# Four graph layers on one core: edge mask, third normalisation, opening and last stores in another order

## The chip, the cores and the metric

One NeuronCore of one Trainium2 chip. The metric is the device time of one execution in microseconds (us); less is better. In the rows PE is TensorE's matmul, PEld its weight load, DVE is VectorE, ACT is ScalarE, POOL is GpSimd and SP is SyncE; a name with a q behind it (SPq) is the engine's queue, which issues DMAs.

## The reference, cut to what matters

x is 384 x 1024 in fp32. Each of four stages is `x = x + stage(relu(layernorm(x)))`; edges are 6144 pairs (src, dst) with a type and a weight.

```python
def _L0_gnn_ref(x, edge_index, edge_type, ...):          # stage 1
    q = x @ wq.T + bq; k = x @ wk.T + bk; v = x @ wv.T + bv
    q2, k2, v2 = (q @ wiq.T + biq), (k @ wik.T + bik), (v @ wiv.T + biv)   # 16 heads of 64
    mask = full((N, N), -inf).at[src, dst].set(softplus(edge_type_weights)[edge_type - 1])
    # the diagonal, where no edge fell on it, is softplus(edge_type_weights)[3]
    attn = softmax(einsum('hnd,hmd->hnm', q2, k2) / 8 + mask)
    return einsum('hnm,hmd->hnd', attn, v2) @ wo.T + bo
stage 2: relu(A(h @ W1) + b1), then A(. @ W2) + b2       # A: scaled sum over edges and self loops
stage 3: relu(h @ Wself0 + mean(h) @ Wneigh0 + b0), then the same with Wself1, Wneigh1, b1
stage 4: h @ W.T + bias, W[row, col] += edge_weight over the edges (row, col) = (src, dst)
```

## The kernel before

The 384 rows of x are NT = 3 tiles of 128 rows, the 1024 columns KT = 8 tiles of 128. Each fp32 operand of a matmul is split into a rounded part and its rest ("hi", "lo"), and a product is three matmuls (`mm3`, lines 1294 to 1296). ScalarE writes each hi, VectorE the matching lo. Weights come in units of 128 x 1024 through a ring of four buffers (`raw`): SyncE loads a unit as four DMAs (`load_turned`), VectorE transposes its 32 x 32 blocks into PSUM (`flip`, line 868), ScalarE rounds it (`hi_of_unit`, 590), VectorE takes the rest (`lo_of_unit`, 877), TensorE multiplies. Every engine has its program written out in order, and semaphores couple them.

**Opening.** SyncE issues the three tiles of x, the four edge arrays, and then the first four weight units. VectorE takes mean and variance of each tile; ScalarE normalises tiles 0 and 1 (line 606), VectorE tile 2 (904). TensorE's `turn` transposes the normalised tiles, column tile k by column tile k, three row tiles for each k; five PSUM banks (`TURN_BANKS`) take turns. `turn_hi` (636) and `turn_lo` (924) split them. After column tile 2 TensorE transposes the biases and edge arrays (`small`, 1313 to 1320), ScalarE copies them out (656, 657), and TensorE waits for these copies (`small_read`) before the first unit.

**Edge tables.** GpSimd clears three tables in HBM (`clear`, 439), builds codes of the edges (464 to 474, behind `small_read`), and adds the 48 groups of 128 edges by indirect DMAs (487). It then reads the tables back: three DMAs for a row tile and a table, the first table plain (503), the other two with an adding DMA (500), each waiting for the one before it on the same tile. Row tiles 0 and 1 go first for all three tables, then row tile 2. After this GpSimd builds, for each row tile, the diagonal part of the mask (508, 509), scales the softplus values (512, 513), and puts the mask together (521 to 527): a chain of ten operations on 128 x 384 values, each waiting for the last. VectorE's `kinds` (980) has masked the type bits of a tile, at units 2, 4 and 7 of layer 4 (`TAKE_AT`), where ScalarE copies the other two fields (675, 676).

**Scores.** In the last quarter of layer 5 TensorE computes the scores of the first heads between value blocks: (0,0) and (0,1), a value block (24 matmuls), (0,2) and (1,0), a second value block, (1,1) and (1,2), then the first transposes of probabilities (1410). VectorE's `mask_block` (996) adds the mask and takes the maximum, and frees the PSUM banks of the scores; it waits for all three row tiles of the mask (line 1094). Attention over 16 heads follows, with ScalarE, VectorE, GpSimd and TensorE coupled head by head.

**Third normalisation.** Before stage 3, ScalarE normalises tiles 0 and 1, VectorE tile 2 in one operation (904). TensorE transposes (`turn_second`, 1630), the split of the transposed values goes first (`turn_hi`, `turn_lo`: eight pieces each), and then that of the untransposed ones in six halves (`norms_hi` 629, `norms_lo` 910). TensorE multiplies a weight unit, then the adjacency (`aggregate`, 1543), which waits for three of the six halves.

**End.** The last stage needs 384 of the 1024 output columns; GpSimd adds the bias to both parts of x (573), SyncE stores 640 right and 384 left columns of each row tile.

## Time and profile before

| | us |
|---|---|
| median of 3 runs (lowest, highest) | 609.64 (609.46, 610.67) |
| the profiled execution, its own time | 615.38 |
| span of its instructions in the profile | 613.5 |
| TensorE busy | 584.6 |
| VectorE, ScalarE, GpSimd busy | 404.5, 271.2, 224.9 |
| mean granted clock of TensorE | 0.993 |

The span goes from the first to the last instruction of the profiled execution; all rows come from that one execution. A matmul is counted busy until its modelled end, so TensorE's busy time holds some waiting that is not visible as idle time; how often it truly waits is to be seen in its idle times. The granted clock is 1.00 at 2.4 GHz and 0.50 at 1.2 GHz.

### The profile page before, as it was taken

To read this page: it belongs to the slowest core of one execution; us is meant where nothing else is said; L and a number is where in the kernel's file an instruction comes from. 1 tells how busy PE (TensorE), PEld (TensorE's weight loads), DVE (VectorE), ACT (ScalarE), POOL (GpSimd) and SP (SyncE) were. 2 spreads that over 40 slices of the span, in tenths; PEclk is the share of its full clock that TensorE was granted. 3 is DMA by queue.
4 is the path that set the end of the run, shared out by engine and by line. 5 is a ranking of instruction groups with operands and counts; after the bars stand their busy time and mean duration, and the time that the engine had idled before them with its cause. 6 is when DMAs were issued, how large, how long until landed. Compare 5 with 4: busy or idle time off the path is not lost.

```text
span 613.5 us, 9472 instructions
## 1 busy us (share of the span) xinstructions
PE 584.6 (95%) x3486; PEld 543.0 (88%) x3486; DVE 404.5 (66%) x754; ACT 271.2 (44%) x452; POOL 224.9 (37%) x256
## 2 busy tenths in 40 slices
PE   3999999999999969999999999999979999999995
PEld 3999999999999958778999999888779999888885
DVE  6999986766776737998887644432786332525454
ACT  5422244333353427999335644422354333424211
POOL 6957888876359994666101000000020000000013
PEclk9999999999999998999999999999999999999999
DMA  9997575679995645002347344544152344553002
GB/s 238 291 337 144 106 139 119 124 178 233 242 201 137 106 77 104 2 1 35 74 107 164 103 112 154 173 127 136 37 103 75 109 125 138 158 177 113 1 22 81
DMA packets 109228, 78.24 MB, mean 128 GB/s; under 512 B 46713, under 2 KB 101860, under 8 KB 109184
## 3 DMA queue, kind: packets, MB, share of 16 engines
q1 hardware_dynamic: 95872, 62.21, 37.9%
q0 software_dynamic: 13104, 15.42, 13.8%
q8 instruction: 26, 0.43, 0.3%
q14 instruction: 18, 0.15, 0.1%
q10 hardware_dynamic: 208, 0.03, 0.0%
HBM read 70.68 MB, written 6.96 MB: 127 GB/s over the span
## 4 chain that ended last, share of the span: by engine, by line
PE 48%; DMA 16%; POOL 16%; DVE 8%; issue 6%; ACT 4%; SPq 1%; POOLq 0%; DVEq 0%; ACTq 0%
PE ps L1294 14%; PE ps L1296 14%; PE ps L1295 14%; DMA cells<-rows,place 8%; POOL cells L487 4%; DMA cells_own<-cells 3%; POOL tmp L523 3%; DMA tmp<-cells 3%; POOL cells L439 2%; DMA cells<-d_act 2%; ACT b_hi L710 2%; DVE b_lo L1008 2%; POOL tmp L524 1%; PE ps L1543 1%; PE ps L1558 1%
## 5 line engine op out<-in xcount | busy, mean ns | idle before, releaser
L1294 PE MATMUL ps<-a_hi,ring_hi 128*128 128x384 f32 (+1 forms) x352 | 118.6, 337 | 0.9 <-DVE a_lo L924 0.5
L1296 PE MATMUL ps<-a_lo,ring_hi 128*128 128x384 f32 (+1 forms) x352 | 117.8, 335 | 0.0
L1295 PE MATMUL ps<-a_hi,ring_lo 128*128 128x384 f32 (+1 forms) x352 | 117.8, 335 | 0.0
L875 DVE TENSOR_TENSOR ring_lo<-raw,ring_hi 128x1024 fp32r<-128x1024 f32 (+2 forms) x56 | 67.3, 1219 | 54.6 <-ACT ring_hi L585 54.4
L487 POOL DMA_INDIRECT cells<-rows,place x48 | 74.5, 1552 | 23.9 <-issue 11.3
L585 ACT ACTIVATE ring_hi<-raw 128x1024 fp32r<-128x1024 f32 (+2 forms) x56 | 57.5, 1047 | 57.7 <-PE ps L1296 57.7
L868 DVE STREAM_TRANSPOSE ps<-raw 128x1024 f32<-128x1024 f32 x56 | 70.0, 1251 | 1.1 <-DMA raw<-in_L_gnn_wq_dram 0.9
L877 DVE TENSOR_TENSOR ring_lo<-ps,ring_hi 128x1024 fp32r<-128x1024 f32 x56 | 67.4, 1205 | 4.4 <-ACT ring_hi L590 4.2
L1294 PEld LDWEIGHTS ps<-a_hi,ring_hi 128*128 128x128 f32 (+1 forms) x352 | 65.9, 187 | 1.6 <-DVE ring_lo L877 0.7
L1295 PE MATMUL ps<-ring_hi,d_act 128*128 128x512 f32 (+2 forms) x172 | 66.2, 385 | 0.0
L1295 PEld LDWEIGHTS ps<-a_hi,ring_lo 128*128 128x128 f32 (+1 forms) x352 | 65.9, 187 | 0.1
L1296 PEld LDWEIGHTS ps<-a_lo,ring_hi 128*128 128x128 f32 (+1 forms) x352 | 65.9, 187 | 0.1
L1294 PE MATMUL ps<-b_hi,ring_hi 128*128 128x384 f32 x192 | 64.8, 338 | 0.0
L1296 PE MATMUL ps<-b_lo,ring_hi 128*128 128x384 f32 x192 | 64.2, 335 | 0.0
L1295 PE MATMUL ps<-b_hi,ring_lo 128*128 128x384 f32 x192 | 64.2, 334 | 0.0
L590 ACT ACTIVATE ring_hi<-ps 128x1024 fp32r<-128x1024 f32 x56 | 56.9, 1021 | 15.2 <-DVE ps L868 12.1
L573 POOL TENSOR_TENSOR x_sb<-x_sb,mask 128x384 f32<-128x384 f32 (+1 forms) x6 | 7.6, 1286 | 149.4 <-ACT tmp L842 146.0
L1294 PE MATMUL ps<-ring_hi,c_act 128*128 128x256 f32 (+2 forms) x168 | 55.7, 332 | 0.0
L1296 PE MATMUL ps<-ring_lo,c_act 128*128 128x256 f32 (+2 forms) x168 | 55.2, 329 | 0.0
L567 POOL TENSOR_TENSOR adj<-adj,ident 128x128 fp32r<-128x128 f32 x3 | 1.3, 448 | 111.7 <-PE ps L1613 111.7
L690 ACT ACTIVATE b_hi<-ps,bias 128x384 fp32r<-128x384 f32 (+1 forms) x24 | 13.9, 581 | 57.0 <-PE ps L1296 57.0
L785 ACT ACTIVATE tmp<-ps,bias 128x384 f32<-128x384 f32 (+1 forms) x20 | 11.6, 581 | 61.3 <-PE ps L1296 61.3
(245 smaller groups left out, 1284.8 us busy)
## 6 DMA issues: line engine op xcount, KB each, us to landing
raw<-in_L_gnn_W_dram SPq DMA_DIRECT2D x22, 512.0 KB, 3.7
raw<-in_L_gnn_W_self_dram SPq DMA_DIRECT2D x16, 512.0 KB, 4.4
raw<-in_L_gnn_W_neigh_dram SPq DMA_DIRECT2D x16, 512.0 KB, 4.0
cells<-d_act POOLq DMA_DIRECT2D x24, 192.0 KB, 7.5
raw<-in_L_gnn_wq_dram SPq DMA_DIRECT2D x32, 128.0 KB, 5.7
raw<-in_L_gnn_wiq_dram SPq DMA_DIRECT2D x32, 128.0 KB, 7.4
raw<-in_L_gnn_wk_dram SPq DMA_DIRECT2D x32, 128.0 KB, 2.8
raw<-in_L_gnn_wik_dram SPq DMA_DIRECT2D x32, 128.0 KB, 2.9
```

Source lines behind the costliest of these rows:

```text
L439: eng.dma_start(table[:, m], as32(blank[:, m])).then_inc(blanked[c], 16)
L487: eng.indirect_dma_start(cells[c][:, :], bass.IndirectOffsetOnAxis(place[:, g:g + 1], 0), rows[:, g, :], None, bounds_check=N * N + P - 1, ...
L523: link(eng.tensor_scalar(t3, kind, float(c << 23), sp[:, 3, c - 1:c], ALU.is_equal, ALU.mult))
L585: eng.activation(d, r, ACT.Copy).then_inc(w_hi, 1)
L590: eng.activation(ring_hi[:, s, :], flipped(s if bank is None else bank), ACT.Copy).then_inc(w_hi, 1)
L690: eng.activation(LAYER_OUT[L][0][:, bass.ds(o, 1), :], src_, ACT.Identity, bias=bias[:, row]).then_inc(acc_hi, 1)
L868: eng.transpose(to, raw[:, s, :].rearrange("p (b k r) -> p k b r", b=QUADS, r=QW)).then_inc(turned_up, 1)
L875: eng.tensor_tensor(d, r, as32(h), ALU.subtract).then_inc(w_lo, 1)
L877: eng.tensor_tensor(ring_lo[:, s, :], flipped(s if bank is None else bank), as32(ring_hi[:, s, :]), ALU.subtract).then_inc(w_lo, 1)
L1294: eng.matmul(out_, l[0], r[0], start=first, stop=False)
L1295: eng.matmul(out_, l[1], r[0], start=False, stop=False)
L1296: return eng.matmul(out_, l[0], r[1], start=False, stop=last)
```

## The change

1. Mask: GpSimd no longer waits between the reads of row tile 2. It issues the first of them, scales the softplus values, builds the three diagonal parts, issues the second read, and issues the third after the first pair of operations of row tile 0. The first of the ten operations of each row tile moves to VectorE, into `kinds`, with buffers of its own (`kind_0`).
2. Third normalisation: VectorE normalises tile 2 in two halves; TensorE's transposes of column tiles 0 to 3 wait for the first alone. The six halves of the untransposed split come in another order, two on ScalarE and one on VectorE ahead of the transposed ones.
3. Opening: the first weight unit is loaded ahead of the edge arrays. `turn` transposes five column tiles of row tile 0 as soon as that is normalised, then five of row tile 1, then row tile 2. `small` comes after the first unit's matmuls, into bank 6, and its copies after the second unit's rounding; TensorE's wait for them moves to the first `keys`.
4. End: GpSimd adds the bias to the right part of the last row tile ahead of the left part, without waiting for its normalisation; SyncE stores it ahead of the left part of row tile 1.

```diff
-        mask_tmp = [tmp[:, 2 * CELL * N:2 * CELL * N + N], tmp[:, 2 * CELL * N + N:2 * CELL * N + 2 * N],
-                    cells_own[:, CELL * N:CELL * N + N]]
+        kind_0 = [tmp[:, 2 * CELL * N:2 * CELL * N + N], cells_own[:, CELL * N:CELL * N + N], row_isd[:, :]]
+        mask_tmp = tmp[:, 2 * CELL * N + N:2 * CELL * N + 2 * N]
...
-        def wait_normed(eng, n, t):
+        def wait_normed(eng, n, t, half=HALF - 1):
             if t < NORM_ACT[n]:
                 eng.wait_ge(normed_act, sum(NORM_ACT[:n]) + t + 1)
             else:
-                eng.wait_ge(normed_dve, n * NT - sum(NORM_ACT[:n + 1]) + t + 1)
+                eng.wait_ge(normed_dve, n * NT - sum(NORM_ACT[:n + 1]) + t + 1 + (n == 3 or n == 2 and half))
 
...
+            load_turned(0, 0, 0)
             for j, v in enumerate((src, dst, etype)):
                 eng.dma_start(stage_i[:, j * P:(j + 1) * P], v.rearrange("(g p) -> g p", p=P)).then_inc(ids_in, 16)
             eng.dma_start(stage[:, 3 * P:4 * P], eweight.rearrange("(g p) -> g p", p=P)).then_inc(ids_in, 16)
             eng.wait_ge(x_in[0], 16)
-            for s in range(SLOTS):
+            for s in range(1, SLOTS):
...
-                eng.wait_ge(xb_ready, 2 * t + 2)
+                eng.wait_ge(xb_ready, 2 * t + 2 if t < NT - 1 else 2 * t + 1)
...
             store_left(0)
+            store_right(2)
             store_left(1)
-            store_right(2)
...
+            def read_table(c, t):
+                eng.wait_ge(added[c], 16 * (G // CHAINS))
+                if c:
+                    eng.wait_ge(cells_read[t], 16 * STRIPS * c)
+                for m in strips:
+                    if c:
+                        eng.dma_start(cells_in[t][:, m], tables[c][t][:, m],
+                                      accum_op=ALU.add).then_inc(cells_read[t], 16)
+                    else:
+                        eng.dma_start(cells_in[t][:, m], tables[c][t][:, m]).then_inc(cells_read[t], 16)
+
+            for c in range(CHAINS):
+                read_table(c, 0)
+                read_table(c, 1)
+            read_table(0, 2)
+
+            eng.wait_ge(soft_step, 3)
+            link(eng.tensor_tensor(sp[:, 3, :], sp[:, 3, :], sp[:, 2, :], ALU.add))
+            eng.tensor_scalar(sp[:, 3, :], sp[:, 3, :], 1.0 / SCALE, None, ALU.mult).then_inc(sp_up, 1)
 
             eng.wait_ge(ids_flat, 1)
             for t in range(NT):
                 away = mask[:, t, :]
                 link(eng.tensor_scalar(away, iota[:, :], -float(t * P), part[:, 0:1], ALU.add, ALU.is_equal))
                 link(eng.tensor_scalar(away, away, -1.0, -FAR, ALU.add, ALU.mult))
-
-            eng.wait_ge(soft_step, 3)
-            link(eng.tensor_tensor(sp[:, 3, :], sp[:, 3, :], sp[:, 2, :], ALU.add))
-            link(eng.tensor_scalar(sp[:, 3, :], sp[:, 3, :], 1.0 / SCALE, None, ALU.mult))
+            read_table(1, 2)
 
             for t in range(NT):
-                eng.wait_ge(cells_read[t], 16 * STRIPS * CHAINS)
                 cell = cells_in[t].rearrange("p (m a) -> p m a", a=CELL)
-                away, (t2, t3) = mask[:, t, :], mask_tmp[:2]
+                away, t2, t3 = mask[:, t, :], kind_0[t], mask_tmp
                 eng.wait_ge(kind_up, t + 1)
                 kind = cell[:, :, 0].bitcast(I32)
-                link(eng.tensor_scalar(t2, kind, 0.0, sp[:, 3, ETYPES - 1:ETYPES], ALU.is_equal, ALU.mult))
                 for c in range(1, ETYPES):
                     link(eng.tensor_scalar(t3, kind, float(c << 23), sp[:, 3, c - 1:c], ALU.is_equal, ALU.mult))
                     link(eng.tensor_tensor(t2, t2, t3, ALU.add))
+                    if t == 0 and c == 1:
+                        read_table(2, 2)
...
-            for t in range(NT):
-                wait_normed(eng, 3, t if t < NT - 1 else NT)
+            for t in range(NT - 1):
+                wait_normed(eng, 3, t)
                 for c in (slice(0, N), slice(N, F)):
                     eng.tensor_tensor(x_sb[:, t, c], x_sb[:, t, c], brow[:, c], ALU.add).then_inc(xb_ready, 1)
+            t, left, right = NT - 1, slice(0, N), slice(N, F)
+            eng.wait_ge(var_up, 4 * NT)
+            eng.tensor_tensor(x_sb[:, t, right], x_sb[:, t, right], brow[:, right], ALU.add).then_inc(xb_ready, 1)
+            wait_normed(eng, 3, NT)
+            eng.tensor_tensor(x_sb[:, t, left], x_sb[:, t, left], brow[:, left], ALU.add).then_inc(xb_ready, 1)
...
+            def third_hi(t, half):
+                c = slice(half * BANK, (half + 1) * BANK)
+                wait_normed(eng, 2, t, half)
+                eng.activation(c_n[0][:, t, c], tmp_n[:, t, c], ACT.Relu).then_inc(n_hi, 1)
...
-            eng.wait_ge(turned_small, 1)
...
             turn_hi(0, range(3, KT), a_t)
             hi_of_unit(1, 1)
+            eng.wait_ge(turned_small, 1)
+            eng.activation(bias[:, :], ps[:, 6, 0:NB], ACT.Copy).then_inc(small_read, 1)
+            eng.activation(idx[:, :, :], ps[:, 6, P:P + 5 * G].rearrange("p (a g) -> p a g", a=5), ACT.Copy)\
+               .then_inc(small_read, 1)
             eng.wait_ge(small_read, 2)
...
+            third_hi(0, 0)
+            third_hi(0, 1)
             turn_hi(KT, range(KT), a_t)
-            norms_hi(2, c_n)
+            for half in range(HALF):
+                third_hi(1, half)
+                third_hi(2, half)
...
+            def third_lo(j, t, half):
+                c = slice(half * BANK, (half + 1) * BANK)
+                eng.wait_ge(n_hi, len(PARTS) + j + 1)
+                eng.scalar_tensor_tensor(c_n[1][:, t, c], tmp_n[:, t, c], 0.0, as32(c_n[0][:, t, c]), ALU.max,
+                                         ALU.subtract).then_inc(n_lo, 1)
...
+                link(eng.tensor_scalar(kind, kind, (ETYPES - 1) << 23, None, ALU.bitwise_and))
+                eng.wait_ge(sp_up, 1)
+                eng.tensor_scalar(kind_0[t], kind, 0.0, sp[:, 3, ETYPES - 1:ETYPES], ALU.is_equal,
+                                  ALU.mult).then_inc(kind_up, 1)
...
-            norm_tile(2, 2)
+            coefs(2, 2)
+            eng.wait_ge(coef_up, 3 * NT)
+            for half in range(HALF):
+                c = slice(half * BANK, (half + 1) * BANK)
+                eng.tensor_scalar(tmp_n[:, 2, c], x_sb[:, 2, c], mv[:, 2, 0:1], rstd[:, 2:3], ALU.subtract,
+                                  ALU.mult).then_inc(normed_dve, 1)
+            third_lo(0, 0, 0)
             turn_lo(KT, range(KT), a_t)
-            norms_lo(2, c_n)
+            third_lo(2, 1, 0)
+            third_lo(3, 2, 0)
+            third_lo(1, 0, 1)
+            third_lo(4, 1, 1)
+            third_lo(5, 2, 1)
             aggregated_lo(KT, row_inv, b_t)
...
-                eng.wait_ge(xb_ready, 2 * t + 1)
+                eng.wait_ge(xb_ready, 2 * t + 1 if t < NT - 1 else 2 * t + 2)
...
+                first = range(len(banks))
+                for t in range(NT - 1):
+                    wait_normed(eng, norm, t)
+                    for k in first:
+                        eng.transpose(ps[:, banks[k], t * P:(t + 1) * P], tmp_n[:, t, k * P:(k + 1) * P], ident[:, :])
+                wait_normed(eng, norm, NT - 1)
                 for k in tiles:
-                    if k >= len(banks):
+                    if k not in first:
                         eng.wait_ge(t_lo, n + k - len(banks) + 1)
                     for t in range(NT):
-                        if k == 0:
-                            wait_normed(eng, norm, t)
+                        if k in first and t < NT - 1:
+                            continue
                         tr = eng.transpose(ps[:, banks[k % len(banks)], t * P:(t + 1) * P], tmp_n[:, t, k * P:(k + 1) * P],
                                            ident[:, :])
                     tr.then_inc(t_up, 1)
 
             def small():
                 eng.wait_ge(bias_in, 16 * 9)
-                eng.transpose(ps[:, 4, 0:NB], bias_rows[:, :], ident[0:NB, 0:NB])
+                eng.wait_ge(t_lo, KT)
+                eng.transpose(ps[:, 6, 0:NB], bias_rows[:, :], ident[0:NB, 0:NB])
                 eng.wait_ge(ids_flat, 1)
                 for j in range(5):
-                    tr = eng.transpose(ps[:, 4, P + j * G:P + (j + 1) * G], stage[:, j * P:(j + 1) * P],
+                    tr = eng.transpose(ps[:, 6, P + j * G:P + (j + 1) * G], stage[:, j * P:(j + 1) * P],
                                        ident[0:G, 0:G])
                 tr.then_inc(turned_small, 1)
 
-            turn(0, range(0, 3), 0)
-            small()
-            turn(0, range(3, KT), 0)
+            turn(0, range(KT), 0)
 
             def keys(u):
-
-
+                if u == 0:
+                    eng.wait_ge(small_read, 2)
...
-                if x_split:
-                    eng.wait_ge(small_read, 2)
...
                         turned_unit(L, u, u % SLOTS, u >= 2, u == 0)
+                        if u == 0:
+                            small()
...
-                wait_normed(eng, 2, NT - 1)
                 for k in range(KT):
+                    wait_normed(eng, 2, NT - 1, k // (KT // HALF))
```

## Rows read from the trace of the kernel before

**Rows 1.** The page's busy time, share of the span and instructions of each engine

```profile
PE 584.6 (95%) x3486; PEld 543.0 (88%) x3486; DVE 404.5 (66%) x754; ACT 271.2 (44%) x452; POOL 224.9 (37%) x256
```

**Rows 2.** TensorE's waits: who waited for whom, us in total, times, longest

```profile
PE ps L1309 <- ACT tmp L606: 10.0, 2, 8.6
PE ps L1398 <- DVE nmx L996: 6.5, 6, 5.6
PE ps L1634 <- ACT tmp L606: 1.6, 1, 1.6
```

**Rows 3.** Timeline of TensorE, 221 to 240 us: start, us, line, operation, count, [idle before]

```profile
221.21 0.39 PE L1294 MATMUL ps<-ring_hi,b_hi 128*128 128x256 f32 x1
...
229.96 2.29 PE L1398 MATMUL ps<-d_act,c_act 64*128 64x384 f32 x12 [5.61 <-DVE nmx L996]
...
236.84 1.32 PE L1398 MATMUL ps<-d_act,c_act 64*128 64x384 f32 x12
```

**Rows 4.** Stretch after that wait: busy us and instructions by engine, granted clock, DMA

```profile
229.96:235.70 5.74, 5.74 (x28) 5.17 (x29) 3.72 (x15) 3.68 (x13) 3.52 (x5) 0.50 0.93 172
```

**Rows 5.** Timeline of VectorE, 218 to 229 us

```profile
218.08 2.35 DVE L877 TENSOR_TENSOR ring_lo<-ps,ring_hi 128x1024 fp32r<-128x1024 f32 x2 [0.49 <-ACT ring_hi L590]
228.86 0.56 DVE L996 CUSTOM_DVE_ANT_0 tmp<-ps,mask 128x384 f32<-128x384 f32 x1 [8.43 <-POOL mask L527]
```

**Rows 6.** Timeline of GpSimd, 128 to 229 us

```profile
153.54 2.64 POOL L503 DMA_DIRECT2D cells_own<-cells  x3
...
175.33 2.61 POOL L500 DMA_DIRECT2D cells_own<-cells  x3 [6.55 <-DMA cells_own<-cells]
...
185.47 1.78 POOL L521 TENSOR_SCALAR tmp<-tmp,sp 128x384 f32<-128x384 int32 x1
...
227.72 0.99 POOL L527 TENSOR_TENSOR mask<-mask,tmp 128x384 f32<-128x384 f32 x1
```

**Rows 7.** Waits from 150 to 232 us

```profile
POOL cells_own L500 <- DMA cells_own<-cells: 16.5, 2, 9.9
```

**Rows 8.** The line L980, VectorE: duration min/median/max, first and last start

```profile
L980 DVE TENSOR_SCALAR tmp<-tmp x2: 426/427/428, 170.2 to 178.5; 128x384 int32<-128x384 int32 x2
L980 DVE TENSOR_SCALAR cells_own<-cells_own x1: 422/422/422, 191.0 to 191.0; 128x384 int32<-128x384 int32 x1
```

**Rows 9.** The table reads issued from 175 to 176 us (line L500)

```profile
DMA to landing us min/median/max: 5.7/6.1/6.6
```

**Rows 10.** Timeline of TensorE, opening

```profile
10.42 1.97 PE L1309 MATMUL ps<-ident,tmp 128*128 128x128 f32 x8 [1.35 <-ACT tmp L606]
...
13.13 2.25 PE L1309 MATMUL ps<-ident,tmp 128*128 128x128 f32 x15
...
20.02 0.45 PE L1294 MATMUL ps<-a_hi,ring_hi 128*128 128x384 f32 x1 [0.42 <-DVE ring_lo L877]
```

**Rows 11.** Timeline of VectorE, opening

```profile
11.06 1.26 DVE L868 STREAM_TRANSPOSE ps<-raw 128x1024 f32<-128x1024 f32 x1 [0.87 <-DMA raw<-in_L_gnn_wq_dram]
12.23 1.46 DVE L924 SCALAR_TENSOR_TENSOR a_lo<-ps,a_hi 128x384 fp32r<-128x384 f32 x3
```

**Rows 12.** Timeline of ScalarE, opening

```profile
12.81 1.02 ACT L590 ACTIVATE ring_hi<-ps 128x1024 fp32r<-128x1024 f32 x1
```

**Rows 13.** Timeline of GpSimd, opening

```profile
19.95 0.40 POOL L464 TENSOR_SCALAR wedge<-idx 128x48 f32<-128x48 f32 x1
```

**Rows 14.** Timeline of VectorE, third normalisation

```profile
449.89 3.81 DVE L924 SCALAR_TENSOR_TENSOR a_lo<-ps,a_hi 128x384 fp32r<-128x384 f32 x8 [0.95 <-ACT a_hi L636]
453.62 3.69 DVE L910 SCALAR_TENSOR_TENSOR c_act<-tmp,c_act 128x512 fp32r<-128x512 f32 x6
```

**Rows 15.** Timeline of TensorE, same place

```profile
455.65 6.59 PE L1543 MATMUL ps<-adj,c_act 128*128 128x384 f32 x35 [0.62 <-DVE c_act L910]
```

**Rows 16.** Timeline of SyncE's queue at the end

```profile
607.20 0.43 SPq L394 DMA_DIRECT2D out_dram<-x_sb  x1
608.19 0.33 SPq L398 DMA_DIRECT2D out_dram<-x_sb  x1
```

26 lines of the change are left out of this document (1 added, 25 removed).

## The prediction, made before the result was known

> **What bounds the kernel now.** I read the page first. TensorE is busy 584.6 of 613.5 us, all others far less [rows 1]. So the end moves only with time in which TensorE has nothing to do or a slow clock, and the next view is its list of waits [rows 2]. It is short: the opening (10.0 us, 8.6 of them until the first normalised tile), the scores (6.5 us in six waits, one of 5.6), and the third normalisation (1.6). These are the places that the change touches, and outside them TensorE is continuous, so that whatever is won at one of them passes to the end in full.
>
> The largest is the wait for the mask. TensorE's timeline has 5.61 us of idle time before the score blocks at 229.96 [rows 3]. It is put down to VectorE (the maxima of line 996). VectorE itself had sat for 8.43 us by 228.86, waiting for GpSimd's last mask operation, line 527; it was free at 218.08 + 2.35 = 220.43 [rows 5]. GpSimd ends that operation at 227.72 + 0.99 = 228.71 [rows 6]. So the scores wait for one serial chain on GpSimd. The wait costs more than itself: after it the granted clock is 0.50 (1.2 GHz) for 5.74 us [rows 4].
>
> **Mask, the gain.** In GpSimd's timeline [rows 6] the chain is: three reads at 153.54 (2.64), a wait, three reads, a wait, three reads at 175.33 (2.61), then eight small operations until 185.47, then three row tiles until 228.71. The two waits for the reads of row tile 2 are 16.5 us [rows 7]. The eight small operations take 185.47 - 177.94 = 7.53; a row tile takes (228.71 - 185.47) / 3 = 14.41. Its first operation, which goes to VectorE, is 1.78 and some 0.08 until the next, so 12.6 is left.
>
> New chain, with the same read times. Reads issued by 156.2; small operations to 163.7, inside the first wait (9.9 long, so until 166.1); second reads to 168.8. Then row tile 0 needs VectorE's `kinds`. That starts at 170.2 and now has a second operation of the same shape, 0.43 each with a handover [rows 8], so it is ready near 171.2. First pair of operations, 2.9: 174.1. The third reads want the second ones landed, as before at 175.33; issued by 177.9. The rest of row tile 0 is 12.6 - 2.9 = 9.7: 187.6. The other two at 12.6: 212.8. Their `kinds` are at 178.5 and 191.0 [rows 8], in time.
>
> The opening makes this chain later. GpSimd's first operation behind `small_read` is at 19.95 [rows 13]. TensorE ended the first unit at 20.02 - 0.42 = 19.6 [rows 10]; the small transposes now come after it. Taking 1 us for these and 0.6 for the two copies, from 20.0, the arrays are there near 21.5, or 1.5 later. The mask is then complete at 214.3 against 220.4, when VectorE can use it: 6 us of cover. Without that cover each further us is a us of stall. The last reads leave near 179.4 and land 5.7 to 6.6 later [rows 9], 186; ScalarE's copies of that tile and `kinds` come near 190.5 [rows 8]. That cover is 4 us, and TensorE runs another unit or two ahead of it.
>
> So the whole wait goes: -5.61. The score blocks and value blocks after it then run at full clock. From 229.96 to 236.84 TensorE did twelve score matmuls and one value block of 24. At full clock twelve take 1.32 and the block 229.96 - 5.61 - 221.21 = 3.14 [rows 3]. That is 4.46 in place of 6.88, a gain of 2.42. What is queued behind them? The second block of maxima on VectorE starts from 220.4 too, and GpSimd is free to scale probabilities, which it was not; VectorE was 8.43 late, more than the 8.03 that I claim. Together -8.0. Bounds: -5.6 if the clock falls all the same, -8.4 from VectorE's wait. I take -8.0, since both rows lead there. The three added VectorE operations (0.43 each) lie in its own idle time; if not covered, 1.3 at most.
>
> **Third normalisation.** VectorE is idle 0.95 before the first `a_lo` at 449.89 [rows 14]. With the first half normalised some 0.4 earlier (half of a 1024-wide operation), TensorE's transposes start 0.4 earlier, and one of the untransposed halves (3.69 / 6 = 0.61 each) fills VectorE's gap; I put `a_lo` 0.3 earlier, at 449.6. `aggregate` waited for three untransposed halves and TensorE idled 0.62 for them [rows 15]. Now two are left behind the eight `a_lo`: 449.6 + 3.75 + 1.25 = 454.6 against the 455.65 of before. TensorE's weight unit in between starts 0.3 earlier and ends 455.65 - 0.62 - 0.3 = 454.7. So -0.95. VectorE's further work also starts 0.9 earlier, so the lead is kept. Bounds: -0.3 (only the start moves) and -1.2.
>
> **Opening.** The load of the first unit goes ahead of the arrays; VectorE's transpose of it, now at 11.06 after 0.87 of waiting, can start at 10.2 [rows 11]. That alone would win 0.9. But the order of `turn` takes it back. Before, column tile 0 was complete after two transposes from 10.42, column tile 2 after eight; eight take 1.97 [rows 10]. Now five of row tile 1 go first: column tile 0 is complete after six, four later, about 0.9, and column tile 2 after eight, as before. ScalarE's three roundings, near 0.4 each, then pack behind 12.0 and its rounding of the first unit starts near 13.2, not 12.81 [rows 12]. VectorE's first `a_lo` starts near 12.5 instead of 12.23 [rows 11] and the chain of VectorE up to the second unit's lo, for which TensorE waited at 20.02 [rows 10], slides with it. The small transposes fit between the first and second unit, where TensorE waits anyway. I take +0.4. Bounds: -0.9 (the full gain of the load) and +1.0 (small transposes in full on the path).
>
> The clock has a say here. The first eight transposes take 0.25 us each, the fifteen from 13.13 only 0.15 [rows 10], and TensorE had done nothing but transposes and the small ones up to there. By that, work moved forward could bring the fast transposes forward too, up to 8 x 0.1 = 0.8. The Trainium skill, page "TensorE: Matmul & The Clock Gate", section "Part 4: PE-mode transpose", says that transposes do not count as activity for the clock in the way matmuls do. By that page the earlier transposes would raise nothing and the opening stays at +0.4; by the row alone it could be -0.4. This trace leans against the page's sentence.
>
> **End.** The right part of row tile 2 is stored at 607.20, the last left part at 608.19 [rows 16]. The first goes ahead; the second hangs on TensorE's last product and stays. One transfer fewer beside the last one: -0.1, bounds 0 and -0.5. VectorE's last addition now waits for both parts of the bias, which GpSimd has done before TensorE ends.
>
> **Sum.** -8.0 - 0.95 + 0.4 - 0.1 = -8.65. The profiled execution takes 615.38, 1.9 more than its span of 613.5; it should come to 606.7, its span to 604.9. The runs' median of 609.64 is 5.7 below the profiled one; I take the same difference from it, 601.0.
>
> **Rivals.**
>
> A. *The wait is shorter outside the profile.* The timed runs are 5.7 faster than the profiled one, and the span alone is 3.9 above their median. If this lies in GpSimd's DMA chain, the stall of 5.61 is then only some 1.7 and the clock hardly falls; in place of -8.0 only -2 to -4.5 is left, thus 604.5 to 607. For it: the chain is one of many small DMAs. Against: nothing shows where the difference lies. Chance 0.15.
>
> B. *The wait comes back in part.* The scores start early but something else holds them (the clock falls all the same, the third normalisation gives only its 0.3), so -5.6 - 0.3 + 0.4: 603 to 604. For it: the blocks after the wait were never seen at full clock. Against: VectorE was idle for 8.43 us there [rows 5]. Chance 0.14.
>
> C. *The opening wins.* Load and clock forward, -0.9 in place of +0.4, with the normalisation at its best: 599.2 to 599.9. Chance 0.07.
>
> D. *Slower: the last table read is late.* It now stands behind VectorE's `kinds` and an operation pair. ScalarE and VectorE wait for its landing in the middle of layer 4's last unit, and all weights behind it queue. It has 4 us of cover there; it decides from some 4 + 4 (TensorE's lead of about a unit) + 9 (what is won elsewhere) = 17 us of delay, and beyond this each us costs one. At 18 us the time would be 611. For it: one chain, two new waits in it. Against: it was worked out at only 1.5 later. Chance 0.03. That the change does nothing, because the wait for the mask only moves to the reads, would need the same chain 14 us later than worked out: 0.02.
>
> **How the numbers follow.** The forecast case, 600.0 to 602.4 by the bounds of its small terms, has 0.59; it gives the time, 601.0. The range reaches to C below and over B and most of A above: 599.4 to 605.4, leaving out some 0.05 above in A, 0.04 in C, and 0.05 in D and no change. A measurement here tells about 0.2% (1.2 us) from no change. All cases but D and no change lie below 608.4: faster 0.95, same 0.02, slower 0.03.
>
> **What would show it.** Right: no idle time over 1 us of TensorE between 215 and 240, granted clock 1.00 throughout there, GpSimd's last mask operation before 216, VectorE's first maximum near 220.8; `aggregate` starting 4.8 us after the first a_lo of that place, in place of 5.76; second unit near 20.4. Wrong: GpSimd waiting for `kinds` beyond 172, its row tiles at more than 12.6, a landing of the third reads after 190, or a profiled execution that gains 8.6 while the timed ones gain half of it.

## The result, and the profile after

The changed kernel takes 607.68 us (median of 14 runs, 606.48 to 610.13). The kernel before, run beside it, takes 612.71 us (14 runs, 609.46 to 614.70). The ratio is 0.9931, with a 95% interval of 0.9911 to 0.9951, so it is faster by 5.0 us. The profiled execution takes 608.49 us with a span of 606.7, against 615.38 and 613.5: 6.9 less. The prediction was 601.0 (599.4 to 605.4). Its sign was right and its number was 6.7 too low.

The page after, first part (it answers to [rows 1]): the same matmuls in a shorter span.

```profile
PE 583.8 (96%) x3486; PEld 541.7 (89%) x3486; DVE 407.2 (67%) x758; ACT 271.2 (45%) x452; POOL 219.8 (36%) x253
```

TensorE's waits (who waited for whom, us in total, times, longest), beside [rows 2]:

```profile
PE ps L1335 <- ACT tmp L617: 11.2, 2, 8.6
PE ps L1667 <- ACT tmp L617: 1.6, 1, 1.6
PE ps L1470 <- DVE tmp L1035: 1.0, 2, 0.8
PE ps L1429 <- DVE nmx L1014: 0.9, 5, 0.2
```

The wait for the scores fell from 6.5 to 0.9 us. The one of the opening rose from 10.0 to 11.2.

**The mask.** GpSimd's timeline after (start, length), beside [rows 6]:

```profile
156.57 1.19 POOL L511 TENSOR_TENSOR sp<-sp 128x4 f32<-128x4 f32 x1
...
167.35 2.77 POOL L500 DMA_DIRECT2D cells_own<-cells  x3 [2.38 <-DMA cells_own<-cells]
174.16 1.78 POOL L527 TENSOR_SCALAR tmp<-tmp,sp 128x384 f32<-128x384 int32 x1 [4.03 <-DVE tmp L997]
...
177.33 2.74 POOL L500 DMA_DIRECT2D cells_own<-cells  x3 [0.30 <-POOL tmp L528]
...
214.08 1.03 POOL L533 TENSOR_TENSOR mask<-mask,row_isd 128x384 f32<-128x384 f32 x1
```

The small operations lie between the reads and the last operation ends at 215.11 (forecast 214.3). The wait of 4.03 us is for VectorE's `kinds`, not for a read. VectorE's timeline ([rows 5]) then shows no wait ahead of the first maximum, and one window of all engines gives the clock, where [rows 4] had 0.50:

```profile
221.00 2.36 DVE L892 TENSOR_TENSOR ring_lo<-ps,ring_hi 128x1024 fp32r<-128x1024 f32 x2 [0.49 <-ACT ring_hi L601]
223.41 0.56 DVE L1014 CUSTOM_DVE_ANT_0 tmp<-ps,mask 128x384 f32<-128x384 f32 x1
```

```profile
215.00:240.00 25.00, 24.23 (x200) 21.41 (x198) 18.38 (x52) 16.51 (x40) 7.95 (x13) 1.00 0.75 123
```

The score blocks at 236.84 in [rows 3], the second twelve matmuls behind the wait, now start at 231.52. From the start of the second weight unit to there it was 216.82 us and is 208.58: 8.24 less, where 8.0 was forecast.

**The opening.** Three timelines after, of VectorE, TensorE and GpSimd, beside [rows 10, 11, 13]:

```profile
9.41 1.29 DVE L896 BATCH_NORM_STATS2 stats<-x_sb 128x6 f32<-128x512 f32 x2 [2.23 <-DMA x_sb<-in_x_dram]
...
12.23 1.25 DVE L883 STREAM_TRANSPOSE ps<-raw 128x1024 f32<-128x1024 f32 x1
...
21.21 1.23 DVE L892 TENSOR_TENSOR ring_lo<-ps,ring_hi 128x1024 fp32r<-128x1024 f32 x1 [0.19 <-ACT ring_hi L601]
```

```profile
12.55 1.33 PE L1335 MATMUL ps<-ident,tmp 128*128 128x128 f32 x5 [2.65 <-ACT tmp L617]
13.67 1.27 PE L1343 MATMUL ps<-ident,tmp 128*128 128x128 f32 x5
15.26 2.18 PE L1343 MATMUL ps<-ident,tmp 128*128 128x128 f32 x9 [0.32 <-DVE a_lo L939]
...
22.51 0.51 PE L1353 MATMUL ps<-ident,wedge 48*128 48x48 f32 x5
22.94 0.44 PE L1322 MATMUL ps<-a_hi,ring_hi 128*128 128x384 f32 x1
```

```profile
23.63 0.40 POOL L466 TENSOR_SCALAR wedge<-idx 128x48 f32<-128x48 f32 x1 [2.30 <-ACT idx L670]
```

The second unit starts at 22.94 against 20.02. Most of that stands in the first line: VectorE waits 2.23 us for x's last row tile and starts its statistics at 9.41. Before, it started them at 7.28, so 2.13 of the 2.92 are there; the other 0.79 come after it (13.53 from there to the second unit, 12.74 before). The landing of x's three tiles (shortest, median, longest, from issue) was 3.2, 4.2 and 5.6 us before and is now

```profile
DMA to landing us min/median/max: 3.2/4.2/7.7
```

**Third normalisation and end.** VectorE, then TensorE at the third normalisation ([rows 14, 15]); VectorE, GpSimd and SyncE's queue at the end ([rows 16]):

```profile
444.36 3.80 DVE L939 SCALAR_TENSOR_TENSOR a_lo<-ps,a_hi 128x384 fp32r<-128x384 f32 x8
```

```profile
449.51 2.75 PE L1576 MATMUL ps<-adj,c_act 128*128 128x384 f32 x13
```

```profile
597.20 1.56 POOL L582 TENSOR_TENSOR x_sb<-x_sb,mask 128x640 f32<-128x640 f32 x1 [2.16 <-DVE mv L900]
597.68 1.49 DVE L1309 TENSOR_SCALAR tmp<-x_sb,mv,rstd 128x128 f32<-128x128 f32 x2
600.04 0.43 SPq L396 DMA_DIRECT2D out_dram<-x_sb  x1
601.63 0.56 DVE L1293 TENSOR_TENSOR x_sb<-ps,x_sb 128x384 f32<-128x384 f32 x1 [0.77 <-PE ps L1752]
```

VectorE has no idle time before `a_lo` any more, and the `aggregate` starts without a wait. For a common mark I take VectorE's first residual sum of the third normalisation's input: 437.90 before, 432.60 after. From it to the `aggregate`: 17.75, now 16.91, so -0.84. From there to VectorE's last addition: 151.95, now 152.12, so +0.17. From that addition to the end of the span: 5.9, now 5.1, so -0.8.

The stages sum to +2.92 (opening) - 8.24 (mask) + 0.02 - 0.84 + 0.17 - 0.83 = -6.80, which is the difference of the spans.

### The profile page after: what moved, and what is told of

Read it like the earlier page. It is cut to its first block, busy times and chain, and to the rows that moved or that the text cites. A ratio compares the mean times of both kernels' runs of the same rounds, so it can differ in the third digit from the quotient of the medians.

```text
span 606.7 us, 9477 instructions
## 1 busy us (share of the span) xinstructions
PE 583.8 (96%) x3486; PEld 541.7 (89%) x3486; DVE 407.2 (67%) x758; ACT 271.2 (45%) x452; POOL 219.8 (36%) x253
## 4 chain that ended last, share of the span: by engine, by line
PE 83%; DVE 8%; ACT 5%; issue 2%; DMA 1%; SPq 0%; DVEq 0%; ACTq 0%
PE ps L1322 25%; PE ps L1324 25%; PE ps L1323 25%; ACT b_hi L721 2%; DVE b_lo L1026 2%; PE ps L1576 1%; PE ps L1591 1%; DMA x_sb<-in_x_dram 1%; DVE stats L896 1%; PE ps L1366 1%; PE ps L1646 1%; DVE x_sb L1202 1%; ACT tmp L714 1%; DVE b_lo L1193 1%; DVE ring_lo L892 1%
## 5 line engine op out<-in xcount | busy, mean ns | idle before, releaser
L579 POOL TENSOR_TENSOR x_sb<-x_sb,mask 128x384 f32<-128x384 f32 (+1 forms) x4 | 5.1, 1282 | 145.0 <-ACT tmp L857 145.0
```

## The experiments

Sixteen runs were made in four sets, each set on a chip of its own with the kernel before beside it; three of the sixteen repeat a program. The kernel before had medians of 613.69, 610.51, 613.92 and 612.52 in the four sets, so timed runs are compared within a set. Three marks serve for all: the start of the statistics of x's last tile ("the start"), the end of the second unit's residual parts, and the end of the span.

**First set: which part carries what.** The early load taken out of the changed kernel:

```
-            load_turned(0, 0, 0)
             for j, v in enumerate((src, dst, etype)):
...
-            for s in range(1, SLOTS):
+            for s in range(SLOTS):
```

> The changed kernel with the first weight unit's load back behind the edge arrays; all else as changed. Theory 1 (the load, put right behind x, takes DMA time from the third tile of x): the third tile's statistics start near 7.3 instead of 9.41 us, the second unit's matmuls near 20.4 instead of 22.94, the span is 2.5 less than the changed kernel's 606.7, so about 604.2, and the timed ratio to the kernel before about 0.989. Theory 2 (the order of the transposes and the late small ones cost the 2.9 us): the statistics move, the second unit stays at 22 or later, and the span stays near 606.5.

Measured: 607.76 us (ratio 0.9886, 0.9851 to 0.9922), span 606.0, start 8.81. Neither theory came whole. The start was late without the early load too, against the first; the second unit started at 21.90, 1.0 earlier than in the changed kernel, while the second theory had 22 or later.

The mask alone (the diff's parts on `kind_0`, `sp_up`, `read_table` and `kinds`, on the kernel before):

> The kernel before with the mask part alone. If the mask part is worth what the two traces show (first transposes of probabilities 5.32 us earlier in spite of an opening 2.93 us later, so 8.2), the span is 605.3 and these transposes start at 229.9, with no fall of the granted clock there. If the wait is shorter in executions without a profile (rival A), the timed gain is only 3 to 5 us (ratio 0.992 to 0.995); if not, the ratio is 0.987.

Measured: 609.39 us (0.9906, 0.9872 to 0.9941), span 606.6 (605.3 expected), no wait for the mask. The ratio lies between the two that were expected, 0.992 to 0.995 and 0.987, and its interval reaches into the first.

The opening alone (early load, `turn`, `small`, on the kernel before):

> The kernel before with the opening's part alone. Theory: the second unit starts at 22.9 instead of 20.02, and GpSimd's chain slides by as much as its first operation behind the small arrays (23.63 against 19.95, 3.7), so the wait for the mask stays or grows by 0.8: the span is 616.4 to 617.2, slower than before by 2.9 to 3.7 (ratio 1.005 to 1.006). Rival: the later opening is taken up by the wait for the mask, which would only happen if that chain did not slide; then the span stays 613.5.

Measured: 614.06 us (0.9989, 0.9954 to 1.0023), span 612.5, start 7.79, second unit at 20.86. The theory's 22.9 and 616.4 missed: this execution had the whole opening and an earlier second unit than that. The rival's 613.5 is nearer, but not for its reason, as the opening was hardly later.

The kernel before once more, with no edit:

> The kernel before, unchanged, in another profiled execution. Its timed runs range from 609.5 to 614.7. If GpSimd's chain of indirect DMAs sets that spread (rival A), the profile's last mask operation ends at another time than 228.71 and span and wait move with it, one for one; if the spread has another cause, that operation ends within 0.5 of 228.71 and the wait is 5.6 again. The timed ratio is 1.000.

Measured: 613.98 us (0.9996, 0.9963 to 1.0029), profiled execution 614.22. Its mask and VectorE's wait for it, beside [rows 5, 6]:

```profile
226.42 0.99 POOL L527 TENSOR_TENSOR mask<-mask,tmp 128x384 f32<-128x384 f32 x1
```

```profile
227.56 0.56 DVE L996 CUSTOM_DVE_ANT_0 tmp<-ps,mask 128x384 f32<-128x384 f32 x1 [5.95 <-POOL mask L527]
```

The same program had its mask 1.3 us earlier and its span 1.1 shorter; TensorE's longest wait there was 3.1 us. The 5.61 us of [rows 3] are not a constant of the kernel.

**Second set: the parts of the opening.** The early load alone, on the kernel before:

```
+            load_turned(0, 0, 0)
             for j, v in enumerate((src, dst, etype)):
...
-            for s in range(SLOTS):
+            for s in range(1, SLOTS):
```

> The kernel before with one edit: the load of the first left-over unit is queued right behind x, ahead of the index lists. If the early load takes DMA time from x's last tile, that tile's data land at 6.5 us or later and its statistics start behind a wait of 1 us or more, the whole opening moves back by as much and the time rises by it. If the landing scatters by itself, it lies anywhere from 5.6 to 7.7 us whatever the load's place, and VectorE's flip of the unit, which now comes early, leaves the path: from the third tile's statistics to the end of the second unit's residual parts 12.1 to 12.5 us, against 12.7 in the kernel before; the timed difference is then within 1 us of nothing.

Measured: 611.05 us (1.0006, 0.9978 to 1.0035), span 608.2, start 8.79; from the start to the end of the residual parts 12.76, not 12.1 to 12.5. So VectorE's early flip gains nothing. The wait of 1.40 before the start is what the first theory had, the timed difference is what the second had. VectorE's timeline also shows the mask in time, without any edit to it, and the profiled execution takes only 610.01:

```profile
8.79 1.29 DVE L882 BATCH_NORM_STATS2 stats<-x_sb 128x6 f32<-128x512 f32 x2 [1.40 <-DMA x_sb<-in_x_dram]
...
223.39 0.56 DVE L997 CUSTOM_DVE_ANT_0 tmp<-ps,mask 128x384 f32<-128x384 f32 x1
```

Part of this belongs to the set's chip: GpSimd's chain from its first operation behind the small arrays to its last indirect DMA takes 105.4 to 106.5 us in all four executions of this set, and 107.0 to 111.0 in the fourteen others.

Order of transposes and place of the small ones alone (`turn`, `small` and its readers; the load stays):

```
-            turn(0, range(0, 3), 0)
-            small()
-            turn(0, range(3, KT), 0)
+            turn(0, range(KT), 0)
...
+                        if u == 0:
+                            small()
```

> The kernel before with the other half of the opening: first and second tile's transposes in the third tile's wait, the small transposes behind the first unit, the load where it was. If the order itself costs, the stretch from the third tile's statistics to the end of the second unit's residual parts is 13.0 us as in every kernel so far that has the order (12.7 without), and the second unit starts up to 0.5 us after those parts end. If the cost in the changed kernel came from the load's place with the order, the stretch is 12.7 us here.

Measured: 611.26 us (1.0010, 0.9985 to 1.0035), start 8.21, stretch 13.02. The order costs 0.33 there.

The changed kernel with the whole opening of before (the two diffs above, reversed):

> The changed kernel with the opening of before (load, order of transposes, small ones), so the mask, the third normalisation's halves and the end stay changed. If the opening costs what the parts say (0.3 us of order and up to 0.5 us behind the small transposes) and the mask's wait is gone in either, this is the fastest kernel: its span 604 to 605 us where x's last tile starts its statistics near 7.3 us, and 0.5 to 1 us under the changed kernel when timed, a ratio near 0.988. If the opening's order gives back later what it takes at the start, it is not faster than the changed kernel.

Measured: 607.53 us (12 runs, 606.26 to 608.56), ratio 0.9930 (0.9904 to 0.9957), span 605.5, start 9.05. The ratio was not 0.988; the kernel before was low in this set (610.51). And the start is late in a kernel whose opening is the old one in every part.

The changed kernel once more:

> The changed kernel once more, beside the others on one chip. If the late landing of x's last tile (7.7 us in its first profile) belongs to the early load, it lands later than 7 us again. If it scatters from execution to execution, it lands anywhere from 5.6 to 7.7 us, and the span follows it one for one, since nothing waits for the mask any more: span 606.7 less what the statistics start earlier than 9.41 us.

Measured: 608.65 us (12 runs, 607.40 to 610.58), ratio 0.9951 (0.9923 to 0.9979), span 606.7, start 9.40. The start came out as before to 0.01, as if it belonged to the early load, but it was 9.05 with the old opening. With that opening the kernel is 1.1 us faster in the same set. Two lines of GpSimd show why a later mask chain costs nothing here:

```profile
162.04 2.78 POOL L500 DMA_DIRECT2D cells_own<-cells  x3 [0.80 <-DMA cells_own<-cells]
174.25 1.77 POOL L527 TENSOR_SCALAR tmp<-tmp,sp 128x384 f32<-128x384 int32 x1 [9.44 <-DVE tmp L997]
```

The second reads left 5.3 us earlier than at 167.35, and the first mask operation began at the same time, since it waits for VectorE's `kinds`. In the ten kernels and repeats with new reads and the operation on VectorE, that wait is 2.5 to 9.4 us, and the mask ends at 213.05 to 215.18.

**Third set: mask and end taken apart.** The new order of reads, with the first of the ten operations of each row tile back on GpSimd (on the mask-only kernel; VectorE's operation and its wait for `sp_up` go):

```
+                link(eng.tensor_scalar(t2, kind, 0.0, sp[:, 3, ETYPES - 1:ETYPES], ALU.is_equal, ALU.mult))
                 for c in range(1, ETYPES):
```

> The kernel before with the mask's new order of reads and small operations, but with the first of its eight operations per row tile back on GpSimd. If the order carries most of the gain, GpSimd's last mask operation ends near 213 + 3 x 1.8 = 218.4, still before VectorE can use it (220 to 221), TensorE has no wait of over 1 us there, and the time is that of the mask's change alone, 608 to 610. If both parts are needed, VectorE waits for the mask again.

Measured: 608.63 us (0.9939, 0.9911 to 0.9966), span 605.8, no wait. GpSimd's last operation:

```profile
216.79 1.02 POOL L533 TENSOR_TENSOR mask<-mask,row_isd 128x384 f32<-128x384 f32 x1
```

It ends at 217.8, and VectorE's first maximum is at 221.01 without a wait. The order of the reads carries the gain.

The complement, all reads ahead, the operation on VectorE (against the mask-only kernel):

```
             for c in range(CHAINS):
                 read_table(c, 0)
                 read_table(c, 1)
-            read_table(0, 2)
+            for c in range(CHAINS):
+                read_table(c, 2)
...
-            read_table(1, 2)
...
-                    if t == 0 and c == 1:
-                        read_table(2, 2)
```

> The complement: the reads in the order of before, all nine ahead of the small operations, and the first of the eight operations per row tile on VectorE. It saves 5.4 us of GpSimd's row tiles, so the mask ends at 221.5 to 223.5 where it ended at 227 to 229 in the executions with a long wait, and TensorE's wait falls to 0 to 2 us but is not always gone: timed between the kernel before and the mask's change alone, its slowest runs over 611. If the operation on VectorE alone is enough, no wait of TensorE over 1 us is left and the runs lie within 2 us of each other.

Measured: 610.29 us (0.9968, 0.9935 to 1.0001), 608.54 to 615.90, span 611.9. The mask ends at 223.73, nearly as expected, yet the profiled execution is slow through a wait that neither theory had. VectorE, then TensorE:

```profile
178.71 0.47 DVE L985 TENSOR_SCALAR tmp<-tmp,sp 128x384 f32<-128x384 int32 x1 [7.56 <-POOL sp L512]
```

```profile
182.12 0.63 PE L1300 MATMUL ps<-a_hi,ring_hi 128*128 128x384 f32 x1 [4.26 <-DVE b_lo L992]
```

The added operation waits on VectorE for `sp_up`, which GpSimd gives only behind its last read. VectorE's weight work queues behind it, and TensorE behind that. So in this execution the operation on VectorE is safe only with the other half of the change, which scales `sp` ahead of the last reads.

Changed mask and third normalisation, with end and opening of before (the reversed parts of the diff on `store_right`, `last_add` and the last bias additions):

> The changed mask and third normalisation with the end and the opening of before. Two things at the end are told apart. The store of the right part ahead: if it is worth the 0.8 us by which the stretch from the last addition to the end of the span shrank (5.9 to 5.1 us), this kernel has 5.9 us there again, and its span is 0.6 to 0.8 us over that of the same kernel with the changed end at equal landing of x. The two last normalisations of VectorE, 1.49 us in the changed kernel and 0.67 in the one before: if they are held by GpSimd's addition of the bias running beside them, which the changed end moved there, they take 0.67 us here; if by anything else in the change, 1.49 again.

Measured: 608.35 us (0.9921, 0.9891 to 0.9951), span 606.8, start 9.24. From the last addition (600.83) to the end of the span 5.97 us, and VectorE's two normalisations, of 128x128 and 128x256, are short again (0.35 and 0.41), GpSimd having nothing beside them:

```profile
597.07 0.67 DVE L1303 TENSOR_SCALAR tmp<-x_sb,mv,rstd 128x128 f32<-128x128 f32 x2
```

All loads held until x is in, on the changed kernel with the old opening:

```
+            eng.wait_ge(x_in[2], 16)
             for j, v in enumerate((src, dst, etype)):
```

> The changed mask, third normalisation and end with the opening of before, and all loads of SyncE's queue held until x's third tile is in. If the transfers queued behind x are what keeps the last packets of its third tile back, the tile's statistics start at 7.3 us or before, whatever the kernel; the weights then come later and the second unit waits for them, by up to 1.5 us. If the landing scatters by itself or with other traffic, the statistics start anywhere from 7.3 to 9.1 us and only the later weights are left to see: 1 to 2 us slower than without the hold.

Measured: 607.77 us (0.9915, 0.9885 to 0.9945), span 606.1. VectorE's timeline:

```profile
7.47 1.29 DVE L896 BATCH_NORM_STATS2 stats<-x_sb 128x6 f32<-128x512 f32 x2
...
13.50 1.26 DVE L883 STREAM_TRANSPOSE ps<-raw 128x1024 f32<-128x1024 f32 x1 [3.12 <-DMA raw<-in_L_gnn_wq_dram]
```

x is in time and the start has no wait. The weights then are 3.12 us late, and the residual parts end 14.66 us after the start, 2.0 more than with the old opening unheld (12.67); at most 1.5 had been expected.

**Fourth set: is it the queue behind x?** The same hold on the kernel before:

> The kernel before with one edit: every load of SyncE's queue behind x waits until x's third tile is in. If the transfers queued behind x are what delays its last packets, the statistics start at 7.2 to 7.5 us; if it was chance, anywhere up to 9. Either way the first unit's flip on VectorE starts only near 13.5 us, so the second unit is no earlier.

Measured: 616.40 us, ratio 1.0061 (1.0031 to 1.0091), start 7.28 without a wait. The start alone shows nothing here, as it was 7.28 and 7.38 without the hold too. What fits the slower time is that GpSimd's first operation behind the small arrays, queued behind x as well, comes at 22.25 (19.95 in [rows 13]):

```profile
229.45 0.99 POOL L528 TENSOR_TENSOR mask<-mask,tmp 128x384 f32<-128x384 f32 x1
```

The mask ends 1.7 us later than in [rows 6], and in this kernel the scores wait for it.

One unit's load ahead, then the hold:

```
+            load_turned(0, 0, 0)
+            eng.wait_ge(x_in[2], 16)
             for j, v in enumerate((src, dst, etype)):
```

> Changed mask, third normalisation and end, transposes in the order of before, the first unit's load right behind x, and everything behind that held until x's third tile is in. If the size of the queue behind x sets the delay, one unit of 512 KB is enough for most of it and the statistics start at 8.0 us or later. If it takes the long queue, they start at 7.2 to 7.6 us and the flip of the unit is no longer late: the second unit's residual parts end 12.1 to 12.5 us after, near 20 us, and the span is the least of all, 604 us.

Measured: 607.42 us (8 runs, 607.07 to 607.89), ratio 0.9902 (0.9874 to 0.9929), span 605.7, start

```profile
9.25 1.29 DVE L897 BATCH_NORM_STATS2 stats<-x_sb 128x6 f32<-128x512 f32 x2 [1.81 <-DMA x_sb<-in_x_dram]
```

The start is late with only one unit behind x, in this one execution, and the 604 us of the second case did not come.

The changed kernel with only the order and the small transposes as before:

> The changed kernel with the order of the transposes and the place of the small ones as before, but the early load kept: the corner of the two-by-two that is missing. If the early load delays x, the statistics start at 9.4 us as in the two executions that had it in the changed kernel, against 8.8 to 9.2 in the three that did not; the order is worth 0.8 us less than in the changed kernel from there on: span 605.4 to 605.9. If it does not, the statistics start at 7.3 to 9.0 and the span is under 605.4.

Measured: 608.23 us (0.9935, 0.9909 to 0.9961), span 605.1, start 8.66. Start and span lie in the second case (7.3 to 9.0, under 605.4), which is against a delay by the early load.

The hold once more:

> The same kernel as the one with all loads held, once more. Statistics at 7.3 to 7.6 us again if it is the hold, anywhere up to 9.1 if the first was chance; the span 605.5 to 606.5.

Measured: 607.64 us (9 runs, 607.45 to 608.26), ratio 0.9925 (0.9897 to 0.9954), span 605.8, start 7.37 without a wait.

**What they say together.** Subtract the start from the span. What is left no longer depends on when x landed. Spans are read to 0.1 us, so the last column holds to about 0.1:

| kernel (changed mask, third normalisation and end) | start | span | difference |
|---|---|---|---|
| opening of before | 9.05 | 605.5 | 596.45 |
| early load only | 8.66 | 605.1 | 596.44 |
| one unit ahead, rest held | 9.25 | 605.7 | 596.45 |
| new order, load as before | 8.81 | 606.0 | 597.19 |
| changed kernel, two executions | 9.41, 9.40 | 606.7 | 597.29, 597.30 |
| all loads held, two executions | 7.47, 7.37 | 606.1, 605.8 | 598.63, 598.43 |
| as the first row, end of before | 9.24 | 606.8 | 597.56 |

The fourth row holds some 0.4 that belong elsewhere: its third normalisation takes 17.63 us in place of 16.9, with a granted clock of 0.76 at 440 to 445 us where the others read 1.00 (this adds 0.7, and 0.3 come back by the end).

- *The early load* is worth 0.0. In the old order the stretch from the start to the second unit goes with the pitch of TensorE's fifteen transposes. Where these take 2.25 to 2.93 us it is 12.73 and 12.74 us with the early load, 12.73 to 12.78 without.
- *The new order* costs 0.33 up to the residual parts (13.01 to 13.03 in all five executions that have it, 12.67 to 12.76 in those with the old order and no hold).
- *The small transposes* (0.59 us) cost between nothing and 0.7. In two executions (opening only; new order with the load as before) the second unit starts 0.06 and 0.07 behind the residual parts. There TensorE's matmuls of the first unit run at a pitch of 0.17 from the first one. In the other three (changed kernel twice, new order only), it is 0.50, 0.58 and 0.72, and there the first three to five matmuls keep a pitch of some 0.3. The small transposes fit into TensorE's wait only in the first case. A slow pitch has its price without them too: in the old order, with the fifteen transposes at 3.01 to 3.38 us, the second unit starts 12.86 to 13.25 us after the start (four executions), and 14.22 with 3.46 us and six slow matmuls (early load only on the kernel before).
- *The changed end* gains 0.74, not the 1.1 between the first and the last row: 0.37 of that lies in the opening of the last row's execution, whose fifteen transposes take 3.29 us (2.93 in the first row's). The timed ratios (0.9921 in the third set, 0.9930 and 0.9902 in others for nearly the same kernel with the changed end) don't resolve it.
- *The third normalisation* gains 0.85: 17.74 to 17.75 us from residual sum to `aggregate` in eight of nine executions without its part (18.24 in the ninth), 16.89 to 16.91 in eight of nine with it. No kernel has this part alone.

The start is 7.28 to 7.47 in all three executions with the loads held. Without the hold it is 7.28 to 9.24 in nine with the load in its old place, and 7.79 to 9.41 in five with it early (9.25 in a sixth, with the rest held). What shows the hold at work are the two held executions of the changed kernel: 7.47 and 7.37, against 8.66 to 9.41 in seven of that kernel and its variants. So transfers queued behind x can delay its last packets. How much they delay it in one kernel and not in another is open. The early load's own share, some 0.7 us between the two groups' means (8.88 and 8.14), is less than the scatter within each. The start goes better with another part: 8.66 to 9.41 (mean 9.1) in the seven executions with the changed third normalisation and the load behind x not held, 7.28 to 8.79 (mean 7.8) in the eight without it. Nothing of that part runs in the opening, and no run tells why.

The other table is for the kernels whose mask is unchanged: when GpSimd's last operation ends, and what their profiled execution takes.

| kernel | mask complete | TensorE's longest wait for it | execution |
|---|---|---|---|
| early load only | 222.69 | none | 610.01 |
| new order only | 227.39 | 2.3 | 613.33 |
| kernel before again | 227.41 | 3.1 | 614.22 |
| opening only | 228.16 | 4.2 | 614.27 |
| kernel before, first profile | 228.71 | 5.6 | 615.38 |
| kernel before with hold | 230.44 | 4.8 | 615.95 |

The kernel before ran from 607.82 to 619.25 over all its runs; none of the kernels with the changed mask and the new order of reads had a run over 610.58. The executions come from different chips, and the first row is the one of the second set. The timed runs carry a trace of the same wait, since the clock falls behind it. In the 45 of the kernel before's 121 timed runs that took under 611 us, the mean granted clock is 0.994 to 0.999 (median 0.998). In the 36 over 614 us it is 0.989 to 0.995 (median 0.992). That the lower clock of these runs stands behind this wait is shown in profiled executions alone, but it fits, and with the wait the long runs are gone: the wait removed was also most of the scatter.

## Why the prediction was right and where it was wrong

**Mask: right.** -8.0 forecast, -8.24 measured. The wait and the clock after it came as worked out. The end of the chain, 215.11 for 214.3, is closer than its parts. GpSimd's first operation behind the small arrays was 3.68 later (23.63 against 19.95) where 1.5 had been allowed, and the first mask operation began at 174.16, not 171.2. GpSimd waited for `kinds` until then, beyond the 172 named as a warning, because VectorE's program had moved back with the opening. From there to the end it took 40.95, not 41.6, and the third reads waited for no earlier read. At the forecast cover of 6 us all this cost nothing. The prediction gave the order of reads and the added VectorE operation one joint gain; the order alone suffices.

**Third normalisation: right.** -0.95 forecast, -0.84 measured. The first `a_lo` came 5.15 before `aggregate` (5.76 before). The sign named for this, 4.8, does not follow from the prediction's own times, which give 454.7 - 449.6 = 5.1.

**Opening: a step that failed.** +0.4 was forecast and +2.92 measured. The load's gain, "that alone would win 0.9", is 0.0: VectorE's 0.87 us of waiting in [rows 11] ended a stretch that other work bounded anyway, 12.69 us from the start to the residual parts in the kernel before and 12.67 with the load early. The order was put at +1.3 (to come to +0.4 in all) and costs 0.33, so that these two sum to nearly the forecast is luck. The small transposes were to fit where TensorE waits; they and the slow first matmuls cost 0.45 in this execution, and nothing in two others. The largest term was missing. The prediction took x's landing as fixed, and the start moved from 7.28 to 9.41, or +2.1. No run shows that the moved load did this: the start is 9.05 with the opening of before, and 8.81 with only the load put back.

**End: mis-sized.** -0.1 forecast, bounds 0 and -0.5; -0.7 measured. The store ahead shortens the tail by 0.9 (5.05 against 5.97, old opening with the changed and with the old end). VectorE's last addition comes only 0.17 later although its two normalisations take 0.8 longer; that TensorE's last products set it fits this, and is not tested.

**The baseline: the step that failed most.** The terms give 606.7 for the profiled execution, where 608.49 was measured: 1.8 of the 6.7. The other 4.9 come from the sentence "I take the same difference from it". They alone put the time outside the range: with all stages as forecast and the measured difference of 0.8 it would be 605.9, and with the stages as they came and a difference of 5.7 it would be 602.8. The profiled execution of before had a long wait for the mask and lay 5.7 over a median of three runs, itself a low one (612.71 with 14 runs). With the wait gone most of that difference goes as well: the profiled execution after lies 0.8 over its median. This is Rival A. Its mechanism, a wait that is shorter in most executions than in the profiled one, is what the second table and the clocks of the timed runs show. Its time, 604.5 to 607, is the nearest of all faster cases, though still 0.7 short. It had 0.15.

**Rivals B, C and D** did not come. No clock fell behind the scores, the opening did not win, and the last table read left at 177.33 with its tile's mask in time.

**The clock in the opening.** The first eight transposes took 0.25 us each and the fifteen from 13.13 only 0.15 [rows 10]; by that, moved transposes could have been fast ones. After, all 24 are slow: nine in 2.18 us at 15.26, and the following 128x384 matmuls keep a pitch of some 0.3 until 18.7, then 0.17. The granted clock reads 1.00 from 8 to 25 us in both, so that the slow pitch is a slow clock is inferred from the pitch alone. It also differs between executions of one program: the fifteen transposes take 2.25 us in one of the kernel before and 3.37 in the other, and the last nine take 2.18 and 1.47 in the two of the kernel with all loads held. The Trainium skill, page "TensorE: Matmul & The Clock Gate", section "Part 4: PE-mode transpose", says that transposes don't count as activity for the clock in the way matmuls do. The trace after agrees with that (24 transposes, none fast), the trace of before does not (fifteen at 0.15 behind transposes alone); what decides between them stays open.

## What to carry to other kernels

When a profile and the timed runs differ by more than the noise, find the wait that varies before subtracting a difference: a kernel that loses that wait keeps the times of its shortest runs and loses only the long ones. Take the idle time before an instruction as a gain only if nothing else bounds the same stretch. Transfers queued behind a critical one can delay its last packets, so its landing is not a constant: allow for its scatter (x was usable at 7.28 to 9.41 us over these runs), and give each stage a mark at its start and one at its end, or the scatter is booked on the edit. The best version found is the changed kernel with the opening of before, 607.53 us against 608.65 in the same set; with one unit's load ahead and the rest held it is 607.42 in another, with the narrowest runs (607.07 to 607.89).

## What the runs showed of the hardware

**VectorE beside GpSimd.** The same two normalisations, of 128x128 and then 128x256, take 0.67 us with GpSimd idle (old end) and 1.49 when GpSimd's addition of 1.56 us has begun 0.48 before (changed end):

```profile
L1309 DVE TENSOR_SCALAR tmp<-x_sb,mv,rstd x2: 403/784/1164, 597.7 to 598.8; 128x128 f32<-128x128 f32 x1, 128x256 f32<-128x256 f32 x1
```

Only the first is longer, 1.16 us in place of 0.35. It ends at 598.84, 0.08 after GpSimd's addition (598.76), and the second takes 0.40 as with GpSimd idle. The Trainium skill, page "SBUF — State Buffer", section "SBUF: two separate sides", says that these two engines share a pair of ports as an exclusive lock: of a GpSimd operation and a VectorE operation in a mode that uses the pair too, the one that starts first holds it for its whole instruction and the other waits. The trace agrees in the times. That VectorE's operation runs in such a mode is not shown by any row.

**The last packets of a load.** With nothing queued behind it on SyncE's queue the 1.5 MB of x were usable at 7.28 to 7.47 us in three of three executions (the last tile landed 5.5 to 5.8 us after its issue). With loads behind it this went up to 9.41 (5.6 to 7.7), though all of x had been issued first and on the same queue. In two of those fifteen executions, both of the kernel before, it was as early as with the hold (7.28 and 7.38).
